# Last group of an attention step: four tiles turned first, then mixed in pairs with the features as stationary operand

### Which function is being tuned?

```python
def top_p_attention(X, W1, W2, W3):          # X: (2048, 128)
    q, k = X @ W1.T @ W2.T, X @ W3.T         # 64 wide
    probs = softmax(q @ k.T)                 # (2048, 2048)
    A = probs * mask                         # each row keeps its largest, up to a mass of 0.9
    return A / maximum(A.sum(-1, keepdims=True), 1e-12)

for n in range(2):
    A = top_p_attention(Xa, W1, W2, W3)
    Xf, Xa = R @ Xf, A @ Xa
    Z = Z + Xf @ U1[n].T + Xa @ U2[n].T
z = layernorm(X + Z) * ln_g + ln_b
x = x + z; h = relu(layernorm(x))            # then the fourth layer:
out = x + weights(adj) @ (h @ W + B)         # (2048, 2048) @ (2048, 128)
```

### What was edited?

In the last group of each step all four tiles are turned and copied before any mixing; the copies of the third and fourth go where the two tiles masked before them lay. The mixing takes two tiles at once: a block of 128 features is stationary, 256 columns of the two turned tiles stream, and the result comes out transposed, features by nodes. What was a scale by rows is now one by columns: in step 0 a matmul of ones with a diagonal spreads the reciprocal sums over all partitions, and VectorE multiplies the two halves; the result is the operand of the projections, and is transposed back for the mixing of step 1. In step 1 ScalarE copies the result unscaled, the last linear map follows, and VectorE scales its rows while it adds them to the sum. Two loads of the fourth layer's weights, which waited for the last scaling, wait for that addition, and two others for the first pair.

```diff
@@ -200,11 +200,23 @@
 
         def turned_half(st, g, u):
 
-            return 0 if u % 2 and (g == NG - 2 or st == 0 and g == NG - 1) else N
+            return 0 if u % 2 and g >= NG - 2 else N
 
         def mixed_at(st, g, u):
 
-            return (u % 2) * CH if st and g == NG - 1 else turned_half(st, g, u)
+            return turned_half(st, g, u)
+
+        LEVELS = (NG - 1) * 5
+        ends = (LEVELS + 1,)
+
+        def turned_at(st, g, u):
+
+            if g == NG - 1 and u >= 2:
+                return e_at(st, g, u - 2)
+            return atT[:, (st * NB + g * GRP + u) % 2, :]
+
+        PAIR = 2 * P
+        diag, ones32, spread = junk[0][:, 0:GRP * P], junk[2][:, 0:P], junk[1][:, 0:GRP * P]
...
@@ -366,11 +378,11 @@
                     used = max(n for n in range(2 * NB) if n % len(slots) == at)
                     sp.wait_ge(sg("a_turned"), used + 1)
                 elif at < 2 * GRP + 2:
-                    sp.wait_ge(sg("ax"), 2 * NB - 1 + at - 2 * GRP)
+                    sp.wait_ge(sg("ax"), 2 * NB - 2)
                 elif at < 2 * GRP + 5:
                     sp.wait_ge(sg("a_masked"), 2 * NB)
                 elif at < NB - 1:
-                    sp.wait_ge(sg("xa_out"), 2 * NB)
+                    sp.wait_ge(sg("z_end"), 1)
                 if j >= 4:
                     sp.wait_ge(sg(f"last_in{j % 4}"), j // 4 * 16)
...
@@ -540,10 +552,10 @@
                 def turned(g, u):
                     n = st * NB + g * GRP + u
                     act.wait_ge(sg("a_turned"), n + 1)
-                    if n >= 2:
+                    if n >= 2 and not (g == NG - 1 and u >= 2):
                         act.wait_ge(sg("ax"), n - 1)
                     o = turned_half(st, g, u)
-                    nc.scalar.activation(atT[:, n % 2, :], ps[:, o:o + N], ACT.Copy).then_inc(sg("at_out"), 1)
+                    nc.scalar.activation(turned_at(st, g, u), ps[:, o:o + N], ACT.Copy).then_inc(sg("at_out"), 1)
 
                 def mixed(g, u):
                     n = st * NB + g * GRP + u
@@ -637,28 +649,21 @@
                 else:
                     copy(tail[:, 0:DONE], ps[:, 0:DONE], "x_last")
                     copy(zx2, ps[:, N:N + DONE], "zxa2")
-                    turned(NG - 1, 0)
-                    turned(NG - 1, 1)
-                    mixed(NG - 1, 0)
+                    for u in range(GRP):
+                        turned(NG - 1, u)
                     scaled(zb, zb, range(FRONT), "ln5", ACT.Identity)
-                    turned(NG - 1, 2)
-                    mixed(NG - 1, 1)
-                    turned(NG - 1, 3)
-                    mixed(NG - 1, 2)
+                    act.wait_ge(sg("ax"), 2 * NB)
+                    nc.scalar.activation(tail[:, DONE:N].rearrange("p (i c) -> p i c", i=2),
+                                         blocks(ps[:, N:N + 2 * CH], 2)[:, :, 0:PAIR],
+                                         ACT.Copy).then_inc(sg("x_end_out"), 1)
                     scaled(xb, pa, range(FRONT), "ln6", ACT.Relu)
-                    mixed(NG - 1, 3)
                     continue
-                turned(NG - 1, 0)
                 for u in range(GRP):
-                    if u + 1 < GRP:
-                        turned(NG - 1, u + 1)
-                    mixed(NG - 1, u)
-                if st == 0:
-                    copy(tail[:, DONE:N], ps[:, 0:CH], "x_rest")
-                    copy(qT[:, DONE:N], ps[:, N:N + CH], "q_rest")
-                    copy(kT[:, DONE:N], ps[:, N + CH:N + 2 * CH], "k_rest")
-
-            copy(tail[:, DONE:N], ps[:, 0:CH], "x_end")
+                    turned(NG - 1, u)
+                copy(spread, ps[:, N + 2 * CH:N + 3 * CH], "spread")
+                copy(qT[:, DONE:N], ps[:, N:N + CH], "q_rest")
+                copy(kT[:, DONE:N], ps[:, N + CH:N + 2 * CH], "k_rest")
+
             for c in range(3):
                 copy(h3T[:, c * CH:(c + 1) * CH], ps[:, (c + 1) * CH:(c + 2) * CH], "h3T", c + 1)
             scaled(zb, zb, range(FRONT, NB), "ln7", ACT.Identity)
@@ -910,6 +915,8 @@
                         pe.wait_ge(sg("e_ready"), n - 1)
                     if g:
                         pe.wait_ge(sg("e_ready"), n)
+                    if st and g == 0 and u == 1:
+                        pe.wait_ge(sg("xa_out"), NB)
                     for c in range(NCH):
                         o = half(g, u) + c * CH
                         rows = slice(c % 2 * DA, c % 2 * DA + DA)
@@ -923,9 +930,9 @@
                     if g == 0 and u == 0:
                         pe.wait_ge(sg("z_xa1" if st else "z_xf2"), 1)
                     pe.wait_ge(sg("a_masked"), n + 1)
-                    if st and g == NG - 1:
-                        if u:
-                            pe.wait_ge(sg("at_out"), n)
+                    if g == NG - 1:
+                        if u >= 2:
+                            pe.wait_ge(sg("at_out"), n - 1)
                     elif g >= NG - 2 and u >= 2:
                         pe.wait_ge(sg("xa_out"), n - 1)
                     elif g == NG - 2 and u == 1:
@@ -940,13 +947,20 @@
                 def mix_a(g, u):
                     n = st * NB + g * GRP + u
                     pe.wait_ge(sg("at_out"), n + 1)
-                    if st and g == NG - 1 and u >= 2:
-                        pe.wait_ge(sg("xa_out"), n - 1)
                     o = mixed_at(st, g, u)
                     for j in range(NB):
                         mm = nc.tensor.matmul(ps[:, o:o + D], atT[:, n % 2, j * P:(j + 1) * P], xa[:, j, :],
                                               start=(j == 0), stop=(j == NB - 1))
                     mm.then_inc(sg("ax"), 1)
+
+                def mix_pair(i, both):
+
+                    pe.wait_ge(sg("at_out"), st * NB + NB - GRP + 3 + i)
+                    o = N + i * CH
+                    for j in range(NB):
+                        mm = nc.tensor.matmul(ps[:, o:o + PAIR], xa[:, j, :], both[:, :, j * P:(j + 1) * P],
+                                              start=(j == 0), stop=(j == NB - 1))
+                    mm.then_inc(sg("ax"), 2)
 
                 if st == 0:
                     pe.wait_ge(sg("raw5_out"), 1)
@@ -1017,18 +1031,29 @@
                                               u2T[:, 1, :], start=True, stop=True)
                     mm.then_inc(sg("zxa2"), 1)
                     pe.wait_ge(sg("zxa2_out"), 1)
-                turn_a(NG - 1, 0)
                 for u in range(GRP):
-                    if u + 1 < GRP:
-                        turn_a(NG - 1, u + 1)
-                    mix_a(NG - 1, u)
-                pe.wait_ge(sg("xa_out"), NB * (st + 1))
+                    turn_a(NG - 1, u)
+                mix_pair(0, atT)
                 if st == 0:
-                    projections(NB - GRP, N - DONE, N, N + CH, "_rest")
-
-            for b in range(FRONT, NB):
-                mm = nc.tensor.transpose(ps[:, (b - FRONT) * P:(b - FRONT + 1) * P], pa[:, b, :], ident[:, :])
-            mm.then_inc(sg("x_end"), 1)
+                    pe.wait_ge(sg("level"), ends[0])
+                    nc.tensor.matmul(ps[:, N + 2 * CH:N + 3 * CH], ones32, diag, start=True,
+                                     stop=True).then_inc(sg("spread"), 1)
+                first = (st * NB + NB - GRP) % len(slots)
+                mix_pair(1, (att[:, first * N:(first + 2) * N] if st == 0 else arena[:, 0:2 * N]).rearrange(
+                    "p (s n) -> p s n", s=2))
+                if st == 0:
+                    pe.wait_ge(sg("x_rest_out"), 1)
+                    nc.tensor.matmul(ps[:, N:N + CH], wq, tail[:, DONE:N], start=True, stop=True).then_inc(
+                        sg("q_rest"), 1)
+                    nc.tensor.matmul(ps[:, N + CH:N + 2 * CH], w3aT, tail[:, DONE:N], start=True, stop=True).then_inc(
+                        sg("k_rest"), 1)
+                    for i in range(GRP):
+                        o = N + 2 * CH + i * P
+                        mm = nc.tensor.transpose(ps[:, o:o + P], tail[:, DONE + i * P:DONE + (i + 1) * P], ident[:, :])
+                    mm.then_inc(sg("x_rest"), 1)
+                    pe.wait_ge(sg("q_rest_out"), 1)
+                    pe.wait_ge(sg("k_rest_out"), 1)
+
             for c in range(3):
                 pe.wait_ge(sg("ln_done"), done_before["ln6"] + 4 * c + 4)
                 for i in range(4):
@@ -1697,7 +1722,27 @@
                 if g + 1 < NG:
                     update_early(st, g + 1)
 
+            def weigh_rest():
+
+                for u in range(GRP):
+                    v.tensor_scalar(diag[:, u * P:(u + 1) * P], ident[:, :], asum[:, (NG - 1) % 2, u:u + 1], None,
+                                    ALU.mult)
+                level[0] += 1
+                assert level[0] == ends[0]
+                v.memset(ones32, 1.0).then_inc(sg("level"), 1)
+                dve.wait_ge(sg("spread_out"), 1)
+                for i in range(2):
+                    dve.wait_ge(sg("ax"), NB - 2 + 2 * i)
```

(16 more changed lines are left out.)

### Where does the old version spend its time?

How to read it: one execution, slowest core, us unless ns; L and a number is a source line. 1 busy time by engine, 2 the same in 40 slices (tenths; PEclk the granted TensorE clock), 3 DMA queues, 4 the chain that set the end, 5 groups by cost and what they waited for, 6 DMA issues and landing times.

```text
span 1278.3 us, 11842 instructions
## 1 busy us (share of the span) xinstructions
PE 857.8 (67%) x3816; PEld 530.5 (42%) x3816; DVE 954.4 (75%) x2081; ACT 637.8 (50%) x728; POOL 40.0 (3%) x57
## 2 busy tenths in 40 slices
PE   3789767938998599976205756658521564765898
PEld 1233355415343344433003646646200353664743
DVE  6899997065768676577998989892798999989420
ACT  5500011024775576546477878723647687862610
POOL 0000000002810000000000000000000000000000
PEclk9989999976999699988557787889755788677899
DMA  8765100066011212120000000000000000120701
GB/s 321 309 248 201 56 0 34 0 273 254 1 66 66 82 79 87 66 113 19 0 0 1 1 1 1 1 1 5 0 1 0 1 1 1 67 99 34 291 5 33
DMA packets 18831, 90.08 MB, mean 70 GB/s; under 512 B 2544, under 2 KB 7888, under 8 KB 8400
## 3 DMA queue, kind: packets, MB, share of 16 engines
q1 hardware_dynamic: 18768, 89.34, 18.1%
HBM read 71.51 MB, written 17.83 MB: 70 GB/s over the span
## 4 chain that ended last, share of the span: by engine, by line
DVE 46%; PE 27%; ACT 14%; issue 6%; DMA 3%; DVEq 3%; SPq 0%; ACTq 0%
DVE matrix_parts L1476 5%; DVE matrix_parts L1594 5%; PE ps L881 4%; PE ps L1067 4%; DVE matrix_parts L1583 4%; ACT matrix_parts L566 3%; PE ps L690 3%; DVE matrix_parts L1373 3%; DVE s L1223 3%; ACT matrix_parts L564 3%; PE ps L947 3%; PE ps L916 2%; PE ps L937 2%; DVE matrix_parts L1227 2%; DVE matrix_parts L1691 2%
## 5 line engine op out<-in xcount | busy, mean ns | idle before, releaser
L916 PE MATMUL ps<-s 64*128 64x512 f32 x256 | 88.4, 826 | 157.3 <-ACT matrix_parts L537 114.2
L423 ACT ACTIVATE arena<-ps 128x512 f32<-128x512 f32 (+3 forms) x24 | 22.5, 952 | 188.2 <-PE ps L731 91.4
L564 ACT ACTIVATE matrix_parts<-matrix_parts 128x2048 f16<-128x2048 f32 x50 | 99.9, 1997 | 32.3 <-DVE matrix_parts L1650 18.9
L916 PEld LDWEIGHTS ps<-s 64*128 64x128 f32 x256 | 29.5, 247 | 202.3 <-ACT matrix_parts L537 130.3
L1373 DVE TENSOR_REDUCE matrix_parts<-ps 128x1 f32<-128x2048 f32 x32 | 73.1, 2288 | 48.0 <-PE ps L916 47.9
L937 PE MATMUL ps<-ident,matrix_parts 128*128 128x128 f32 x416 | 66.0, 328 | 56.9 <-DVE matrix_parts L1691 26.4
L690 PE MATMUL ps<-matrix_parts,s 128*128 (+1 forms) x372 | 87.9, 394 | 18.6 <-DVE matrix_parts L1227 13.7
L566 ACT ACTIVATE matrix_parts<-matrix_parts 128x2048 f16<-128x2048 f32 x50 | 99.4, 1989 | 0.0
L537 ACT ACTIVATE matrix_parts<-ps,matrix_parts 128x2048 f32<-128x2048 f32 x26 | 51.1, 1964 | 92.8 <-DVE matrix_parts L1373 85.5
L947 PE MATMUL ps<-pb,matrix_parts 128*128 128x128 f32 x512 | 76.6, 322 | 30.0 <-ACT matrix_parts L546 30.0
L947 PE MATMUL ps<-pa,matrix_parts 128*128 128x128 f32 x512 | 75.1, 318 | 30.0 <-ACT matrix_parts L546 30.0
(11 more groups left out here) (331 smaller groups left out, 1719.1 us busy)
## 6 DMA issues: line engine op xcount, KB each, us to landing
arena<-in_adj SPq DMA_DIRECT2D x26, 1024.0 KB, 4.9
matrix_parts<-in_adjT SPq DMA_DIRECT2D x16, 1024.0 KB, 7.2
matrix_parts<-layer_weights SPq DMA_DIRECT2D x16, 1024.0 KB, 4.8
layer_weights<-arena SPq DMA_DIRECT2D x12, 1024.0 KB, 3.8
layer_weights<-zb SPq DMA_DIRECT2D x4, 1024.0 KB, 3.8
zb<-in_adj SPq DMA_DIRECT2D x3, 1024.0 KB, 8.2
s<-in_adj SPq DMA_DIRECT2D x3, 1024.0 KB, 8.6
arena<-in_W SPq DMA_DIRECT2D x1, 1024.0 KB, 4.9
```

What stands on the lines that cost most here:

```text
L564: nc.scalar.activation(unread_relu, e, ACT.Relu, scale=-1.0, bias=t, accum_out=act_relu[:, u:u + 1]).then_inc(sg("act_sums"), 1)
L916: mm = nc.tensor.matmul(ps[:, o:o + CH], qT[rows, (g * GRP + u) * P:(g * GRP + u + 1) * P], kT[rows, c * CH:(c + 1) * CH], start=True, sto ...
```

### How fast was the old version?

| | before |
|---|---|
| median of 3 runs | 1286.19 us (1284.41 to 1288.38) |
| profiled execution | 1280.46 us, span 1278.3 us |
| busy: TensorE (PE), VectorE (DVE), ScalarE (ACT) | 857.8 (67%), 954.4 (75%), 637.8 us (50%) |
| chain that ended last, by engine | DVE 46%, PE 27%, ACT 14%, issue 6% |
| mean granted clock of TensorE | 0.841 of full speed |

### What happened to the run time?

Change in run time: +51.6%.

The kernel after takes 1949.39 us (median of 4 runs, 1946.91 to 1950.44) against 1285.30 before: a ratio of 1.5158, interval 1.5129 to 1.5187. The forecast was 1281.0.

The account below looks back on a forecast made before the run. The limit was taken to be the waiting chain between TensorE and ScalarE in each step's last group; gains of 2.2 + 3.5 = 5.7 us, taken as 5.2, gave 1281.0 us, range 1276.5 to 1285.5.

Parts of the forecast that it names:

- The strongest way to slower: Long pairs at 0.30 us per record instead of 0.216: 5.4 us more in step 0, ending near 1291; slower overall 0.07.
- 6.9 was forecast: Mixing two tiles at once in the last group: 32 records of 0.216 us, 6.9 us a pair.
- 0.30 us per record: Time per record of the long pairs if they run at a lower granted clock, instead of 0.216 us.
- The end of step 0: Last group of step 0: projections begin near 882.6 us instead of 884.9; gain about 2.2 us.
- The end of step 1: Last group of step 1: last product starts near 1211.6 us instead of 1215.23; gain about 3.5 us.
- 1.3 forecast: Step 1, behind the second normalisation's twelve scalings: one scaling, the end copy and fewer transposes, about 1.3 us more gained.
- The sum: Both steps' gains, 2.2 + 3.5 = 5.7 us, taken as 5.2 since colder matmuls in the messages may take some back.

### Why was the prediction wrong?

**The main cause.** The kernel after is 664 us slower because one group of rows, the first of step 1, took a slow branch: VectorE's general search for the cuts. For each of four tiles it makes 40 halvings of 3.83 us (from one sum's start to the next) and some 17 us of other work, 680.0 us in the trace where four maskings had taken 9.2. The branch is chosen by the data. The quick search lists 24 values of a row around its cut. It calls the row undecided when the smallest kept value is not above the largest that it drops, or above the edge of what it has listed. In the new order the two sides came out equal: with "equal" no longer counted as undecided and nothing else changed, the new order took 1279.37 us, against 1949.39. Which side they fall on is a matter of last digits. With the old order untouched but the last group's reciprocal sums of step 0 multiplied by 1 - 2^-24, the kernel took 1952.30, and with that factor in the new order it took 1277.62. With the change at the end of step 1 alone, and the old end of step 0, it took 1279.87. So the schedule that the change is about did not lose the time. The slightly different values that the new end of step 0 gives did, in a comparison that a last digit can turn.

**The step that failed** is a term that the forecast put at nothing without a reason. Its sum has two gains, 2.2 us at the end of step 0 and 3.5 at the end of step 1, and takes the rest of the kernel as if the same instructions would run. The runs showed 670.8 us more in that rest, in VectorE's search (680.0 against 9.2). The change alters arithmetic, not just order: the features become the stationary operand, and the scale comes by columns through a matmul. What it computes feeds the comparison that picks the branch. The trace of before showed 32 maskings for 8 groups of four, hence a branch that always went the short way; the code beside it showed the long way. Both could be read ahead, if not which way the digits would fall.

**The strongest way to slower** was given as long pairs at a lower granted clock, near 1291 us. It did not occur: in the kernel after a pair took 7.08 us in either step, at a granted clock of 1.00 of full speed; 6.9 was forecast. For the 0.30 us per record that it supposed there was no row.

**The end of step 0** was to gain 2.2 us, from scalings, transposes and a copy that leave the chain. With "equal" not counted as undecided it gained 32.28 - 30.35 = 1.93, and in the kernel after itself 1.27, where the turns ran at a lower granted clock (0.70 against 0.82). From the end of the last mixing to the first projection it took 0.5 us, before 1.8. The mechanism held.

**The end of step 1** was to gain 3.5 us: the turns no longer wait behind the normalisation's scalings on ScalarE, and the second normalisation's root comes 2.3 us earlier. With "equal" not counted as undecided it gained 43.00 - 39.65 = 3.35, and in the kernel after itself 2.88. VectorE's wait for that root fell from 2.68 to 0.28 us. From the end of the twelve scalings (1205.39 + 4.73 = 1210.12) the last product followed after 6.15 us, before after 7.32 (1203.18 + 4.73 = 1207.91 to 1215.23): 1.2 less, 1.3 forecast.

**The sum** of the schedule was put at 5.7 and taken as 5.2. (Its own times give 884.9 - 882.6 = 2.3 and 1215.23 - 1211.6 = 3.6, 0.1 more each than the gains that it took.) In the kernel that does not count "equal" as undecided the two stretches give 5.28, and its timed runs a ratio of 0.9945 (0.9927 to 0.9963), some 7 us. The difference of the two lies within the interval, and no run here traces it.

What stays open: which step of the new arithmetic moved the digits (the swapped operands, the scale by columns, the matmul that spreads the reciprocals), how far, and in how many rows the two sides met; it was at least one, in the first group of step 1. Nor do the runs tell what was equal: two values at the cut, or the cut and the edge of what the search had listed. The strict comparison is a test and no mend, as it also lets a list pass that ended too early. A verdict that settles only a tie of two values wasn't tried.

If it was a tie, here is a way in which logits that differ could give equal values. The Trainium skill, "ScalarE: Activation LUTs", section "Step-by-step: what each stage is for", says that the scale and bias of an activation are applied before the lookup as one fused multiply-add with a single rounding. Here the bias is the row's negated maximum. No run here looks at the values themselves, so this is cited, not shown.

### What carries over to other kernels?

Before pricing a change of order, ask which branches hang on values that it touches: a line with no record in the trace may be the long side of an If, and where operands swap or a scale moves, a last digit may choose it. A factor of 1 - 2^-24 in the old kernel is a cheap test of that: here it moved the time from 1286.02 to 1952.30 us. Time the schedule with the branch held to one side, and keep that apart from the question whether the branch may be held there in earnest.

### What was not expected of the hardware?

While VectorE searched, TensorE stood nearly still and its granted clock was at the lower of its two levels. From the view by stretch of the kernel after (us; busy time and instructions of each engine, granted clock, DMA share, GB/s):

```profile
989.00:1678.00 689.00, 9.27 (x56) 7.61 (x56) 588.97 (x1361) 11.45 (x12) 0.00 (x0) 0.51 0.00 0
```

0.51 of full speed is the 1.2 GHz level, over 689 us with 9.27 us of work. The Trainium skill, "TensorE: Matmul & The Clock Gate", section "What's actually happening", gives 1.2 GHz as the clock of an idle engine; the trace agrees. When work came back the granted clock rose again, to 0.76 over 1678 to 1700 us and 0.83 over 1700 to 1720. Little of the search is seen later: the end of step 1, some 170 us behind it, took 40.12 us, and 39.65 in the run without it.

The other surprise is how much of the loop is not its sum: of 3.83 us for a halving, the pass over 128x2048 is 2.35. The rest are operations on single columns, 0.15 to 0.22 us each, and idle time, 57.7 us of it ahead of the 160 instructions at the head of the loop (0.36 us a halving).
